# Loads and weight preparation of the first sequence reordered, numerators begun on ScalarE, and the last norm in its own buffer

### What is the reference?

```python
def attention(x, Wqkv, bqkv, Wout, bout, omega, nodes, weights):   # 16 heads of 16, R = 2, M = 32
    q, k, v = split_heads(x @ Wqkv + bqkv)
    def features(u):                       # per head, 2 * 32 features
        un = u / max(norm(u), 1e-12)
        proj = einsum('bhtd,rhdm->rbhtm', un, omega)
        arg = clip(proj * sqrt(2 * max(s, 0)) - s, -20, 20)
        return exp(arg) / sqrt(M) * sqrt(max(weights, 0))
    qf, kf = features(q), features(k)
    # causal, in chunks of 128 tokens
    ctx = qf . cumsum(kf x v);  den = max(qf . cumsum(kf), 1e-6)
    return (ctx / den) @ Wout + bout

def ffn(x, k0, k1, k2, s0, s1, s2):        # boolean kernels: 512x1024, 1024x1024, 1024x256
    dense = lambda kern, h: h @ where(kern, 1.0, -1.0)
    h = s0 * dense(k0, concatenate([x, -x]))
    h = s1 * dense(k1, relu(h) * 2)
    return s2 * dense(k2, relu(h) * 2)

x = layernorm(x + attention(x, ...))
x = layernorm(x + ffn(x, ...))
```

### What does the change do?

The load of wqkv is issued from ScalarE's queue, ahead of the small constants, and the three scalars s0, s1 and s2 behind them; each has a semaphore of its own. TensorE starts on wqkv alone, VectorE waits for bqkv. The gains are made right after the first transposes of x; the two halves of w0's difference stand after the late unit vectors and after the first quad of clips, and the transposes of the next x after the second quad. GpSimd makes w1 and w2 first and scales w0 last. In take_sums of every sequence, ScalarE makes the first product of the numerators. The last norm goes to x_land (called xln_last), all four tiles ahead of residual2, and TensorE turns it in two banks of the attention's ring before the last mlp_out of the stage, so that the network's ring is counted one turn lower afterwards. The diff, with some of the unchanged lines and of the declarations left out:

```diff
...
         stage = h1[:, :, :, :].rearrange("p k s t -> p (k s t)").bitcast(U8)
+        xln_last = x_land
+
         k0_u8 = stage[:, 0:4 * HID].rearrange("p (k n) -> p k n", k=4)
...
+        def f_turn(n, seq):
+            return seq * F_TURNS + n // F_RING - (1 if isinstance(seq, int) and seq == B - 1 else 0)
+
         def f_full(eng, n, seq):
-            eng.wait_ge(f_filled[n % F_RING], seq * F_TURNS + (n // F_RING + 1))
+            eng.wait_ge(f_filled[n % F_RING], f_turn(n, seq) + 1)
...
                 sp.dma_start(xb[32 * i:32 * i + 32, :, :, :], x_blocks[0, i]).then_inc(xb_loaded, 16)
-            sp.dma_start(wqkv_sb[:, :, :], wqkv.rearrange("(k p) n -> p k n", p=P)).then_inc(wqkv_loaded, 16)
-            sp.dma_start(bqkv_sb[:, :], bqkv.partition_broadcast(P)).then_inc(wqkv_loaded, 16)
+            sp.dma_start(bqkv_sb[:, :], bqkv.partition_broadcast(P)).then_inc(bqkv_loaded, 16)
...
             sp.dma_start(k2_u8, k2.rearrange("(k p) n -> p k n", p=P)).then_inc(k_loaded, 16)
-            for n, s in enumerate((s0, s1, s2)):
-                sp.dma_start(col(SRAW + n), s.partition_broadcast(P)).then_inc(k_loaded, 16)
...
                 ts = nc.gpsimd.tensor_scalar
-                pool.wait_ge(gains_ready, KT + 3)
-                ts(w0[:, :, :], w0[:, :, :], col(G0), None, ALU.mult).then_inc(w_ready, 1)
+                pool.wait_ge(k_loaded, 16 * 3)
+                pool.wait_ge(gains_ready, 3)
                 ts(w1[:, :, :], k1_u8, col(G1), col(G1N), ALU.mult, ALU.add).then_inc(w_ready, 1)
                 ts(w2[:, :, :], k2_u8, 2.0, -1.0, ALU.mult, ALU.add).then_inc(w_ready, 1)
+                pool.wait_ge(w_made, KT)
+                ts(w0[:, :, :], w0[:, :, :], col(G0), None, ALU.mult).then_inc(w_ready, 1)
...
         def _(act):
+            act.dma_start(wqkv_sb[:, :, :], wqkv.rearrange("(k p) n -> p k n", p=P)).then_inc(wqkv_loaded, 16)
             for half in range(P // (R * M)):
...
             act.dma_start(cst[:, NODE_R:NODE_R + R], nodes.partition_broadcast(P)).then_inc(vec_loaded, 16)
+            for n, each in enumerate((s0, s1, s2)):
+                act.dma_start(col(SRAW + n), each.partition_broadcast(P)).then_inc(s_loaded, 16)
...
                                    scale=rs[:, 1, 1, t:t + 1]).then_inc(xln_ready, 1)
+
+            def begin_num(c, a):
+                act.wait_ge(den_begun, a * TT + c + 1)
+                act.activation(num[:, 0, :], o_ps[0][:, 0:2, :].rearrange("p a t -> p (a t)"), ACT.Copy,
+                               scale=col(UPPER)).then_inc(num_begun, 1)
...
                     for k in range(KT):
-                        f_full(act, F_XT + k, f)
-                        act.activation(xlnT[:, k, 0, :], fring[F_XT + k][:, :], ACT.Copy, scale=X_SCALE
+                        if a is not None:
+                            f_full(act, F_XT + k, f)
+                        else:
+                            filled(act, F_XT + k, B)
+                        bank = fring if a is not None else ring
+                        act.activation(xlnT[:, k, 0, :], bank[F_XT + k][:, :], ACT.Copy, scale=X_SCALE
                                        ).then_inc(f_high, 1)
...
                     if a is not None:
+                        begin_num(c, a)
                         guess_inverse(c, a)
...
+            def difference(k):
+                dve.wait_ge(k_loaded, 16 * 3)
+                tt(w0[:, k, :], k0_u8[:, k, :], k0_u8[:, KT + k, :], ALU.subtract).then_inc(w_made, 1)
+
             def mlp_gains():
-                dve.wait_ge(k_loaded, 16 * 6)
-
-                for k in range(KT):
-                    tt(w0[:, k, :], k0_u8[:, k, :], k0_u8[:, KT + k, :], ALU.subtract).then_inc(gains_ready, 1)
+                dve.wait_ge(s_loaded, 16 * 3)
                 st.mark(ts(col(SGN, 3), col(SRAW, 3), 0.0, None, ALU.is_gt))
...
                 dve.wait_ge(o_filled, a * TT + c + 1)
-                steps.mark(ts(den_ba[:, 0, :], heads_a, col(LOWER), DEN_MIN, ALU.mult, ALU.max))
-                steps.mark(ts(num[:, 0, :], heads_a, col(UPPER), None, ALU.mult))
-                steps.sync()
+                ts(den_ba[:, 0, :], heads_a, col(LOWER), DEN_MIN, ALU.mult, ALU.max).then_inc(den_begun, 1)
+                dve.wait_ge(den_begun, a * TT + c + 1)
                 steps.mark(stt(den_ba[:, 1, :], heads_b, col(UPPER), den_ba[:, 0, :], ALU.mult, ALU.max))
                 steps.sync()
+                dve.wait_ge(num_begun, a * TT + c + 1)
                 stt(num[:, 1, :], heads_b, col(LOWER), num[:, 0, :], ALU.mult, ALU.add).then_inc(o_drained, 1)
...
-            def residual2(t, f, steps):
+            def residual2(t, f, kept, steps):
...
                 f_full(dve, n, f)
-                stt(y[:, t, :], fring[n % F_RING][:, 0:EMBED], col(FINAL), xln[:, t, :], ALU.mult, ALU.add
+                stt(y[:, t, :], fring[n % F_RING][:, 0:EMBED], col(FINAL), kept[:, t, :], ALU.mult, ALU.add
                     ).then_inc(f_drained[n % F_RING], 1)
-                dve.wait_ge(f_drained[n % F_RING], 1 + f * F_TURNS + n // F_RING + 1)
+                dve.wait_ge(f_drained[n % F_RING], 1 + f_turn(n, f) + 1)
                 steps.mark(nc.vector.bn_stats(stats[:, 0, t, :], y[:, t, :]))
...
-                ts(xln[:, t, :], xres[:, t, :], mv[:, 0, 1, t:t + 1], rs[:, 1, 1, t:t + 1],
+                ts(xln_last[:, t, :], xres[:, t, :], mv[:, 0, 1, t:t + 1], rs[:, 1, 1, t:t + 1],
                    ALU.subtract, ALU.mult).then_inc(xln_ready, 1)
...
                     for k in range(KT):
-                        low(k, f, fring[F_XT + k][:, :], xlnT[:, k, 0, :], xlnT[:, k, 1, :], f_drained[F_XT + k],
-                            False)
+                        bank, drained = (fring, f_drained) if a is not None else (ring, ring_drained)
+                        low(k, f, bank[F_XT + k][:, :], xlnT[:, k, 0, :], xlnT[:, k, 1, :], drained[F_XT + k], False)
                 if a is not None:
...
                         late_unit_vectors(a, steps)
-                        mlp_gains()
+                        difference(0)
                 if f is not None:
                     hidden_first(range(2, HT), f)
-                if following is not None:
+                if following is not None and f is not None:
                     turn_x(following)
...
                                col(TOP), col(BOTTOM), ALU.min, ALU.max).then_inc(ring_drained[BANK[n]], 1)
+                    if f is None and quad == 0:
+                        difference(1)
+                    if f is None and quad == 1:
+                        turn_x(following)
                     if f is not None:
...
                     steps.sync()
+                    for t in range(TT):
+                        layernorm_out(t)
                 if f is not None:
...
                     for t in range(TT):
-                        residual2(t, f, steps)
+                        residual2(t, f, xln if a is not None else xln_last, steps)
                         if beside and t == 1:
                             divide(TT - 1, a, steps)
-                        if last:
-                            layernorm_out(t)
                 if a is not None and more:
...
             turn_x(0)
+            mlp_gains()
             feature_constants()
...
             st.sync()
-            dve.wait_ge(wqkv_loaded, 32)
+            dve.wait_ge(bqkv_loaded, 16)
             dve.wait_ge(consts_made, CONSTS)
...
             def f_bank_free(n, seq):
-                pe.wait_ge(f_drained[n % F_RING], 1 + seq * F_TURNS + n // F_RING)
+                pe.wait_ge(f_drained[n % F_RING], 1 + f_turn(n, seq))
...
             def f_taken(n, seq):
-                pe.wait_ge(f_drained[n % F_RING], 1 + seq * F_TURNS + n // F_RING + 1)
+                pe.wait_ge(f_drained[n % F_RING], 1 + f_turn(n, seq) + 1)
...
-            def hidden0(f):
+            def turn_last(f):
+                pe.wait_ge(xln_ready, f * TT + TT)
                 for k in range(KT):
-                    f_taken(F_XT + k, f)
+                    n = F_XT + k
+                    bank_free(n, B)
+                    for t in range(TT):
+                        ins = turn(ring[n][:, t * P:(t + 1) * P], xln_last[:, t, k * P:(k + 1) * P], ident[:, :])
+                    ins.then_inc(ring_filled[n], 1)
+
+            def hidden0(f, last):
+                for k in range(KT):
+                    if last:
+                        taken(F_XT + k, B)
+                    else:
+                        f_taken(F_XT + k, f)
                 pe.wait_ge(o_drained, f * TT + TT)
...
                         project_in(t, a)
-                if f is not None:
+                if f is not None and a is not None:
                     turn_ln(f)
...
                 if f is not None:
-                    hidden0(f)
+                    hidden0(f, a is None)
                     hidden1(0, f, range(HT))
...
                         mlp_out(t, f)
```

(11 more changed lines are left out.)

### What did one profiled run look like?

One profiled execution on the slowest core, in us unless ns is written; L12 is line 12 of the kernel. 1 busy time (PEld: TensorE's weight loads), 2 busy tenths in 40 slices (PEclk: granted clock), 3 DMA queues, 4 the chain that ended last, 5 costly groups with the idle time before them and its releaser, 6 DMA issues.

```text
span 1415.2 us, 36029 instructions
## 1 busy us (share of the span) xinstructions
PE 1358.8 (96%) x14080; PEld 856.5 (61%) x14080; DVE 1112.4 (79%) x2477; ACT 529.9 (37%) x910; POOL 294.6 (21%) x527
## 2 busy tenths in 40 slices
PE   3889999999999999999999999999999999999987
PEld 2755757566575656747566574656657566574644
DVE  6877888878788787887878788787878878787753
ACT  1434253352525335252443425334252433525311
POOL 2421040502205040130503104050230503114010
PEclk8799999999999999999999999999999999999989
DMA  6100010101001010010101001010000101000000
GB/s 149 31 1 16 1 44 0 40 4 30 15 0 44 0 30 15 0 44 0 44 0 30 15 0 44 0 30 15 23 21 0 44 0 30 15 1 16 2 16 15
DMA packets 90068, 29.25 MB, mean 21 GB/s; under 512 B 71352, under 2 KB 89656, under 8 KB 90040
## 3 DMA queue, kind: packets, MB, share of 16 engines
q1 hardware_dynamic: 89632, 28.85, 8.5%
q10 hardware_dynamic: 408, 0.00, 0.0%
HBM read 20.45 MB, written 8.39 MB: 20 GB/s over the span
## 4 chain that ended last, share of the span: by engine, by line
PE 86%; DVE 10%; issue 2%; ACT 1%; DMA 0%; SPq 0%; DVEq 0%
PE fring L926 32%; PE ring L971 9%; PE fring L938 8%; PE ring L885 7%; PE ring L954 5%; PE o_ps L1000 5%; PE ring L1029 4%; PE ring L1020 3%; PE ring L981 3%; PE o_ps L1007 2%; PE o_ps L910 2%; PE fring L910 2%; PE fring L895 1%; DVE h L588 1%; DVE ssq L613 1%
## 5 line engine op out<-in xcount | busy, mean ns | idle before, releaser
L926 PE MATMUL fring<-h,w 128*128 128x512 f16 x2048 | 465.2, 379 | 0.0
L926 PEld LDWEIGHTS fring<-h,w 128*128 128x128 f16 x2048 | 193.1, 98 | 228.4
L588 DVE SCALAR_TENSOR_TENSOR h<-fring,h 128x512 f16<-128x512 f32 x192 | 130.9, 688 | 136.8 <-ACT h L416 134.8
L380 POOL TENSOR_TENSOR y<-y,mv 128x512 f32<-128x512 f32 x30 | 31.2, 1040 | 950.7 <-DVE rs L833 880.4
L471 ACT ACTIVATE feat<-feat,cst 128x512 f32<-128x512 f32 x256 | 184.2, 722 | 106.4 <-DVE feat L791 106.4
L669 DVE TENSOR_TENSOR probs<-ring,causal 128x512 f32<-128x512 f32 x256 | 163.0, 683 | 76.4 <-PE ring L971 76.4
L791 DVE TENSOR_SCALAR feat<-ring,cst 128x512 f32<-128x512 f32 x256 | 189.3, 803 | 2.4 <-PE ring L954 2.4
L885 PE MATMUL ring<-wqkv_sb,xT 128*128 128x512 f32 (+1 forms) x512 | 177.6, 496 | 14.1 <-DMA bqkv_sb<-in_bqkv 10.9
L416 ACT ACTIVATE h<-fring 128x512 f16<-128x512 f32 x192 | 113.5, 591 | 158.4 <-PE fring L926 130.0
L885 PEld LDWEIGHTS ring<-wqkv_sb,xT 128*128 128x128 f32 x512 | 96.5, 193 | 88.1 <-issue 74.2
L971 PE MATMUL ring<-feat 64*128 64x128 f32 x2048 | 149.0, 286 | 0.3 <-DVE xres L709 0.2
(11 more groups left out here) (116 smaller groups left out, 1595.7 us busy)
## 6 DMA issues: line engine op xcount, KB each, us to landing
xb<-in_x SPq DMA_DIRECT2D x64, 128.0 KB, 3.5
x_land<-in_x SPq DMA_DIRECT2D x16, 512.0 KB, 3.6
out<-y SPq DMA_DIRECT2D x16, 512.0 KB, 3.0
h<-in_k SPq DMA_DIRECT2D x1, 1024.0 KB, 8.1
wqkv_sb<-in_Wqkv SPq DMA_DIRECT2D x1, 768.0 KB, 5.5
h<-in_k SPq DMA_DIRECT2D x1, 512.0 KB, 5.8
bqkv_sb<-in_bqkv SPq DMA_DIRECT2D x1, 384.0 KB, 5.7
om<-in_omega SPq DMA_DIRECT2D x16, 16.0 KB, 3.5
```

The costliest lines, as they stand in the source:

```text
L588: stt(dst, bank, 0.0 if relu else X_SCALE, hi, ALU.max if relu else ALU.mult, ALU.subtract).then_inc(taken, 1)
L926: ins = mm(fring[n % F_RING][:, :], w1[:, k, m * P:(m + 1) * P], h0[:, k, part, :], start=(k + part == 0), stop=(k == HT - 1 and part == 1))
```

### How long did it take before?

| what | before |
|---|---|
| time, median of 3 | 1418.62 us |
| the profiled execution | 1416.99 us, span 1415.2 us |
| PE busy | 1358.8 us (96%) |
| DVE busy | 1112.4 us (79%) |
| ACT busy | 529.9 us (37%) |
| POOL busy | 294.6 us (21%) |
| 0 to 20 us: PE busy, clock | 9.05 us, 1.00 |
| 20 to 60 us: PE busy, clock | 26.04 us, 0.66 |
| 60 to 97 us: PE busy, clock | 32.13 us, 0.91 |
| 97 to 180 us: PE busy, clock | 82.71 us, 1.00 |
| 1330 to 1380 us: PE busy, clock | 41.37 us, 0.90 |
| 1380 to 1416 us: PE busy, clock | 25.98 us, 0.92 |

### What was predicted before the run?

TensorE was taken to limit the loop, mostly VectorE the first sequence (up to 83 us). Terms: 9.1 - 1.9 - 1.1 + 0.6 + 0.5 = +7.2 us, so about 1425.5 us; range 1415.5 to 1428.5.

### Faster or slower?

The kernel needs nearly the same time, 0.5% more.

The changed kernel takes 1425.04 us (median of 6 runs, 1423.43 to 1425.69), the kernel before in the same comparison 1417.50 us (6 runs, 1416.66 to 1418.70). The ratio is 1.005, with a 95% interval of 1.004 to 1.0061: slower by 7.5 us. The profiled execution of the changed kernel took 1423.43 us, with a span of 1421.6 us against 1415.2 us.

The account below looks back on a forecast made before the run.

Parts of the forecast that it names:

- GpSimd's w1 and w2 hold VectorE up: First sequence: w1 (7.17 us) and w2 (1.90), moved beside VectorE's Newton steps on SBUF operands, hold VectorE up; +9.1 us.
- The strongest rival: GpSimd's long instructions don't stop VectorE; the savings alone leave about 1416.7 us; chance of faster 0.15, of same 0.17.
- Weights off VectorE's chain: First sequence: clips start 2.8 us sooner; half of w0 and x's transposes, moved into waits, cost about 0.9; -1.9 us.
- Numerators on ScalarE: take_sums: a 0.40 us step leaves four chunks, the first then waits for ScalarE's state copy; -1.1 us, nothing in the loop.
- The start: Kernel start: weights compete with x for the DMA engines, and the gains wait for late scalars; +0.6 us.
- The end: Last sequence: turning the last norm, before hidden behind VectorE's scale chain, now stands ahead of the last mlp_out; +0.5 us.

### Why was the prediction right, and where its terms were off?

**The main cause: GpSimd's w1 and w2 hold VectorE up.** The forecast was that these two long instructions, moved forward to stand beside VectorE's Newton steps, would hold VectorE for their whole length, 7.17 and 1.90 us, 9.1 us in all. In the changed kernel one step of 64 elements per partition took 7.11 us beside w1 and the next 1.83 us beside w2, where 0.23 us is their length alone; the stretch from the last norms to the transposes of the unit vectors grew from 6.10 to 14.64 us, by 8.54. With nothing changed but that w1 and w2 wait for the difference of w0, the kernel took 1416.23 us instead of 1425.04. With w1 and w2 moved forward on the old kernel, with the earlier gains that they need and the rest of the change left out, it took 1427.07 us instead of 1417.57; the hold was 8.47 us of that, and a later start of the projections, which stayed unexplained, 2.83. Without the early w1 and w2 the loss is gone; with them alone it is there.

The clue was in the trace of before, in a place where it cost little: beside GpSimd's product for the unit vectors a Newton step took 0.96 us and not 0.23. The Trainium skill, "SBUF — State Buffer", section "SBUF: two separate sides", says that one pair of ports is shared between the two engines, that it is locked for the whole instruction, and that VectorE needs it, among others, for instructions with two inputs in SBUF against a GpSimd instruction that reads SBUF. This case agrees: w1 and w2 are made from SBUF (GpSimd empties no bank of PSUM in this kernel), steps with two inputs in SBUF took 7.11, 6.92 and 1.83 us, clips from PSUM and transposes with one input ran beside the same w1 at their own length (four clips in 2.93 us, two transposes in 1.29), and with w1 in eight parts of some 1.25 us no Newton step took over 0.94 us.

**The strongest rival fell.** It said that the long instructions don't stop VectorE and that the savings alone leave 1416.7 us. With the hold taken out by the later start of w1 and w2 the kernel does take 1416.23 us, 1.3 us under the kernel before, where the other terms were forecast to save 1.9. So their sum was nearly right; that the long instructions don't stop VectorE was wrong.

**Weights off VectorE's chain: forecast -2.8 + 0.9, measured -2.24 + 0.58.** The first clip comes 4.79 us after the transposes of xn begin, and came 7.03 us after them before. The step was right, and both parts were a little smaller.

**Numerators on ScalarE: forecast -1.1 in the first stage and nothing in the loop, measured -1.00 and near nothing.** From VectorE's first step on the attention's sums to the last projection out of the first stage it takes 24.29 us in both traces with the product on VectorE, and 23.29 or 23.30 in the four with it on ScalarE. The mechanism was as forecast: in chunks 1 to 3 VectorE's work on the sums shrank by 0.33 us each, and in chunk 0 by 0.12 only, because ScalarE first copies the state and VectorE waits 0.31 us for it. With the hold taken out, VectorE was busy 23.7 us less over the kernel (1088.7 us for 1112.4), and the loop is hardly the faster, 0.4 us in 1,250, as TensorE is its limit.

**The start: forecast +0.6, measured +0.89.** VectorE waited 1.18 us for the three scalars, which now come last in ScalarE's queue. The constants stand behind them, and the first projections were emptied later: at 17.73 us instead of 14.64. The four banks of the ring took up most of this. One trace doesn't fix the size: three other kernels with the same beginning gave +0.50, +0.88 and +1.30.

**The end: forecast +0.5, measured +1.75 between the two traces. This is the term that missed.** The forecast put the norm's four steps first and its transposes ahead of the network's last output product (mlp_out). With the last norm alone put back as it was, the kernel took 1422.99 us instead of 1425.04. From the last projection out to the network's second layer, the three traces with the new end took 27.02 to 27.20 us and the three with the old one 24.65 to 25.68. Two parts are shown. TensorE waits for the first y, which the forecast did not name: 0.81 us in the changed kernel, 0.62 and 0.66 in two others. Some 0.5 of the 0.81 came in because the two products ahead ran faster, in 5.04 us for 5.58. And the transposes, 0.87 us, moved out of a wait onto TensorE's chain. The third part is open. The first layer behind took 9.21 us instead of 8.40, and the granted clock in the wait before it was 0.77 without the transposes and 0.94 with them. But in another trace with the transposes in the wait, at 0.90, the layer took 9.84 us. So the clock in the wait was higher with them in all three traces (0.90 to 0.99, against 0.77 to 0.81), and a gain in the layer behind isn't shown.

**Missed altogether: a gain behind the first stage.** The first 24 projection matmuls of the loop took 8.37 us for 9.75, at a granted clock of 0.94 for 0.80. In the other traces with the full hold they took 8.37 and 8.62 us, in those with none or a shorter one 9.08 and 9.16. So the gain went along with the hold, also where the numerators were still on VectorE (8.37), but what brought the clock up sooner there wasn't tried. That the total comes so close (+7.5 us measured, +7.2 forecast) is luck in part: the hold came out 0.6 us smaller than forecast, the end 1.2 us larger, 1.8 us came back between the first stage and the last, and the medians lie 1.1 us further apart than the two traces in which all this is read. The forecast sum of +7.2 on 1418.62 us gives 1425.8 and not the 1425.5 that was written.

### What carries over to other kernels?

Before an instruction of GpSimd is moved into a gap, look at what VectorE does in that time. Beside small steps with two operands in SBUF, w1 and w2 cost VectorE nearly their full length; beside clips from PSUM or transposes they cost nothing here. One long instruction is the worst case, and a semaphore that puts it 12 us later gave back 8.8 us. Work that already stands in another engine's wait saves nothing when it is moved out: here 0.87 us of transposes came onto TensorE's chain.

### What did the runs show of the hardware?

- A hold is recorded as the length of the held instruction, not as idle time: 7.11 us for a step of 0.23 us. The mean of its line hides it; only the single instruction shows it.
- Two inputs in SBUF are not the only case. In the kernel before, beside GpSimd's product for the unit vectors, a tensor_scalar with one input in SBUF took 1.10 us, where the same step at 20.09 us took 0.20:

```profile
25.25 1.10 DVE L511 TENSOR_SCALAR rn<-rn_t 128x64 int32<-128x64 int32 x1
```

- Against a row of GpSimd instructions every second small VectorE step was held (0.94, 0.22, 0.94, 0.22). GpSimd's eight parts took 10.62 us together and 7.16 as one, mostly because a part of 1024 columns took 1.19 us even beside VectorE's transposes, where an eighth of 7.16 is 0.90.
- A step of VectorE that began 0.09 us after GpSimd's w1, by the records, still passed in 0.23 us (30.23 against 30.14), and the next one was held for 6.92 us. A start 0.12 us behind passed too (28.79 against 28.67), one 0.13 us behind was held (28.70 against 28.57). The recorded start of a GpSimd instruction isn't yet the start of the hold.
- In the kernel with w1 and w2 early alone, three scalar loads were issued on ScalarE's queue from 4.41 to 6.02 us, around the issue of bqkv at 5.17 us on the other, and the first projection, which waits for bqkv, began 1.79 us later than before. The load of wqkv landed late as well (7.1 us for 5.5). The cause stays open.
